# A bias added by VectorE from a table in every partition, in place of a matmul

**Profile.** The page is one execution under the profiler, slowest core; times in us unless marked ns, Lnnn a source line. Parts: engine busy times, 40 slices in busy tenths (PEclk is TensorE's granted clock), DMA queues, the critical chain, the costliest instruction groups (busy, mean ns, idle before and its releaser), DMA issues. The chain is left out here.

```text
span 459.4 us, 12043 instructions
## 1 busy us (share of the span) xinstructions
PE 350.0 (76%) x2936; PEld 289.9 (63%) x2937; DVE 288.2 (63%) x1270; ACT 248.9 (54%) x613; POOL 253.8 (55%) x298
## 2 busy tenths in 40 slices
PE   2264647465759899999998655999999999999700
PEld 1153646364735456666664425999999999999600
DVE  6823232333344878999997653777777767777547
ACT  0122121212241988898995432777777777777444
POOL 5777777777700002667667770566666566666600
PEclk9977765765798999999997557999999999999955
DMA  2165455555673000111111111333322322211078
GB/s 75 54 189 187 140 172 143 169 161 147 185 193 82 1 1 8 43 50 43 41 41 49 54 53 48 86 93 86 85 79 80 81 75 82 75 44 24 2 277 273
DMA packets 49898, 43.29 MB, mean 94 GB/s; under 512 B 7606, under 2 KB 45250, under 8 KB 49870
## 3 DMA queue, kind: packets, MB, share of 16 engines
q1 hardware_dynamic: 41710, 28.13, 21.0%
q0 software_dynamic: 8160, 14.84, 10.7%
HBM read 30.15 MB, written 14.81 MB: 98 GB/s over the span
## 5 line engine op out<-in xcount | busy, mean ns | idle before, releaser
L416 POOL DMA_INDIRECT results<-row_mem,pair_i x95 | 93.3, 983 | 67.9 <-issue 52.3
L379 POOL DMA_INDIRECT grams_mem<-in_L_tok_emb,ids x96 | 90.9, 947 | 33.2 <-issue 27.7
L654 PE MATMUL bank<-row_mem,att_mem 128*128 128x128 f32 x760 | 102.2, 278 | 0.0
L654 PEld LDWEIGHTS bank<-row_mem,att_mem 128*128 128x128 f32 x760 | 94.1, 195 | 0.1
L805 ACT ACTIVATE gramsT_mem<-bank,att_mem 128x128 f32<-128x128 f32 x190 | 59.3, 364 | 48.6 <-PE bank L654 48.6
L1180 DVE SCALAR_TENSOR_TENSOR gramsT_mem<-bank,att_mem,gramsT_mem 128x128 f32<-128x128 f32 x190 | 57.9, 346 | 42.5 <-ACT gramsT_mem L805 40.2
L407 POOL DMA_INDIRECT regions<-row_mem,slot x64 | 61.9, 968 | 28.0 <-issue 16.1
L668 PE MATMUL bank<-wd,gramsT_mem 128*128 x380 | 63.6, 290 | 0.0
L813 ACT ACTIVATE att_mem<-wgu_mem 128x516 f32 x95 | 60.0, 632 | 0.5 <-issue 0.4
L464 PE MATMUL bank<-ident,grams_mem 128*128 128x128 f32 x96 | 22.2, 395 | 44.7 <-DMA grams_mem<-in_L_tok_emb,ids 44.5
L668 PEld LDWEIGHTS bank<-wd,gramsT_mem 128*128 128x128 f32 x380 | 50.1, 192 | 1.5
(11 more groups left out here) (237 smaller groups left out, 588.7 us busy)
## 6 DMA issues: line engine op xcount, KB each, us to landing
grams_mem<-regions SPq DMA_DIRECT2D x95, 66.0 KB, 1.8
wgu_mem<-in_L_ffn_Wg SPq DMA_DIRECT2D x16, 256.0 KB
wgu_mem<-in_L_ffn_Wu SPq DMA_DIRECT2D x16, 256.0 KB
wd<-in_L_ffn_Wd SPq DMA_DIRECT2D x16, 256.0 KB
wgu_mem<-results SPq DMA_DIRECT2D x8, 512.0 KB, 6.8
regions<-pad_row SPq DMA_DIRECT2D x1, 2112.0 KB, 11.7
out_h<-h_all SPq DMA_DIRECT2D x8, 256.0 KB, 5.0
grams_mem<-in_L_tok_emb,ids POOLq DMA_INDIRECT x96, 2.7
```

Source lines behind the costliest of these rows:

```text
L379: pool.indirect_dma_start(grams[:, u, t, n, :], None, emb[n], bass.IndirectOffsetOnAxis(ap=ids[:, b * TPB + t, n:n + 1], axis=0))\
L416: pool.indirect_dma_start(results, bass.IndirectOffsetOnAxis(ap=pair_i[:, u, :], axis=0), yy[:, u % YR, :], None, bounds_check=NPAIR - 1, ...
L654: last = pe.matmul(bank[u % 2][:, c * P:(c + 1) * P], wr[:, u % WR, c * P:(c + 1) * P], xgT[:, u % 2, :], start=True, stop=True)
```

**Old kernel.**

| what | value |
|---|---|
| time, median of 3 runs (lowest to highest) | 463.96 us (460.05 to 464.08) |
| profiled execution: time, span | 461.23 us, 459.4 us |
| busy over the span: TensorE, VectorE, ScalarE, GpSimd | 350.0, 288.2, 248.9, 253.8 us |
| TensorE's granted clock, 320 to 400 us | 1.00 of full |
| first and last result scatter of GpSimd start at | 288.93 us, 436.28 us |
| store of pad rows by SyncE, 2112 KB | 11.7 us from issue to landing |
| VectorE's split of the bias (L920 to L927) | 20.00 to 22.15 us |

**Reference program.**

```python
H = 128; I = 256; E = 32; K = 2
probs = softmax(x @ Wgate + bgate, axis=-1)
router_w, sel = jax.lax.top_k(probs, K)
comb = (jax.nn.one_hot(sel, E) * router_w[..., None]).sum(axis=1)
def body(acc, xs):
    Wg_e, bg_e, Wu_e, bu_e, Wd_e, bd_e, w_e = xs
    h = silu(x @ Wg_e + bg_e) * (x @ Wu_e + bu_e)
    acc = acc + w_e[:, None] * (h @ Wd_e + bd_e)
    return (acc, None)
```

**Modification.** The bias matmul, its operands and their preparation go. VectorE adds the bias while it moves the result out of PSUM, from `bd_all`, in which each partition holds the bias rows of all 32 experts (16 KB a partition, 2 MB in all). One DMA fills it after attention's last matmuls. For its place in `att_mem`, the exponentials (`e_all`) move to `lg_all`, where they are computed in place, and the weight ring `wr` gets memory of its own. VectorE now loads the tile's expert into a register.

```diff
@@ -226,13 +226,13 @@
 
 
 
+        XR = 8
+        YR = 4
+        WR = 4
         GU = 2 * FF + 2 * FC
         wgu_mem = sb("wgu_mem", [P, NE * GU], F32)
         wgu = wgu_mem[:, :].rearrange("p (e n) -> p e n", n=GU)
         wd = sb("wd", [P, NE, FC, C], F32)
-        bias_f = sb("bias_f", [NE, 2 * FF + C], F32)
-        bias3 = sb("bias3", [3 * NE, C], BF16)
-        sel3 = sb("sel3", [3 * NE, NE], BF16)
         total = sb("total", [P, NE], BF16)
         count = sb("count", [P, NE], F32)
         ntile_i = sb("ntile_i", [P, NE], I16)
@@ -245,12 +245,10 @@
         mapc = sb("mapc", [P, 2], F32)
         mapf = sb("mapf", [P, 2], F32)
         tmap = sb("tmap", [1, 2 * P], I32)
+        wr = sb("wr", [P, WR, GU], F32)
         den = sb("den", [P, NT], F32)
         e2 = sb("e2", [P, NT], F32)
         w12 = sb("w12", [P, TOPK, NT], F32)
-        XR = 8
-        YR = 4
-        WR = 4
 
         pair_i = sb("pair_i", [P, XR, 1], U32)
         xg = grams_mem[:, 0:XR * ROW].rearrange("p (r c) -> p r c", r=XR)
@@ -266,11 +264,9 @@
         y_fin = wgu_mem[:, 0:NPAIR * C // P].rearrange("p (g t k c) -> p g t k c", g=NFG, k=TOPK, t=FG)
 
         late = att_mem[:, :].bitcast(F32)
-        e_all = late[:, 0:NT * NE].rearrange("p (t e) -> p t e", e=NE)
-        spare = NT * NE
-        wr = late[:, spare:spare + WR * GU].rearrange("p (r n) -> p r n", r=WR)
-        bias_r = late[0:NE, spare:spare + C]
-        bias_m = att_mem[0:NE, 2 * (spare + C):2 * (spare + C) + C]
+        bias_f = late[0:NE, 0:2 * FF]
+        bd_all = late[:, 0:NE * C].rearrange("p (e c) -> p e c", c=C)
+        e_all = lg_all[:, :, 0:NE]
 
         bank = [ctx.enter_context(nc.psum_tensor(f"bank{i}", [P, 512], F32)) for i in range(8)]
 
@@ -301,7 +297,6 @@
                 .then_inc(sem("wgate_in"), 16)
             sp.dma_start(bias_f[:, 0:FF], bg).then_inc(sem("bias_in"), 16)
             sp.dma_start(bias_f[:, FF:2 * FF], bu).then_inc(sem("bias_in"), 16)
-            sp.dma_start(bias_f[:, 2 * FF:], bd).then_inc(sem("bias_in"), 16)
 
             with sp.Fori(0, B) as b:
                 sp.wait_ge(sem("grams_used"), b + 1)
@@ -319,6 +314,9 @@
                 .then_inc(sem("pads_in"), 16)
 
 
+            sp.wait_ge(sem("attended"), B)
+            sp.dma_start(late[:, 0:NE * C], bd.rearrange("(a e) c -> a (e c)", a=1).to_broadcast([P, NE * C]))\
+                .then_inc(sem("bd_in"), 16)
             sp.wait_ge(sem("map_made"), 1)
             for w in range(RR):
                 sp.wait_ge(sem(f"rows_sent{w}"), 16 * TPB * TOPK * B // RR)
@@ -439,7 +437,7 @@
             pe.wait_ge(sem("identb_made"), 1)
             pe.wait_ge(sem("bp_split"), 1)
             pe.transpose(bank[5][0:3, 0:C // 2].bitcast(BF16), col3[:, 0, :], identb[:, :]).then_inc(sem("bp_turned"), 1)
-            pe.wait_ge(sem("bias_in"), 48)
+            pe.wait_ge(sem("bias_in"), 32)
             for c in range(2 * FC):
                 last = pe.transpose(bank[4][:, P + c * NE:P + (c + 1) * NE], bias_f[:, c * P:(c + 1) * P], ident[0:NE, 0:NE])
             last.then_inc(sem("bias_turned"), 1)
@@ -639,7 +637,6 @@
             keep_clock(FILL[4])
 
             pe.wait_ge(sem("map_made"), 1)
-            pe.wait_ge(sem("bias3_made"), 1)
             pe.wait_ge(sem("experts_in"), 16 * 3 * B)
             pe.wait_ge(sem("slot_read"), B)
 
@@ -662,12 +659,10 @@
                         pe.wait_ge(sem("hh_made"), i + 1)
                         pe.wait_ge(sem("y_made"), i - 1)
                     yb = bank[6 + w]
-                    pe.matmul(yb[:, 0:C], sel3[:, bass.ds(e, 1)].to_broadcast([3 * NE, P]),
-                              bias3[:, :], start=True, stop=False)
                     for c in range(FC):
                         last = pe.matmul(yb[:, 0:C], hhT[:, w, c * P:(c + 1) * P],
                                          wd[:, bass.ds(e, 1), c, :].rearrange("p a n -> p (a n)"),
-                                         start=False, stop=(c == FC - 1))
+                                         start=(c == 0), stop=(c == FC - 1))
                     last.then_inc(sem("y_out"), 1)
                 i = j + 2
                 if live(i, NTILE):
@@ -916,16 +911,6 @@
             dve.sem_inc(sem("setup_done"), 1)
             dve.sem_inc(sem("cols_made"), 1)
 
-            dve.wait_ge(sem("bias_in"), 48)
-            chain(dve.tensor_copy(bias3[0:NE, :], bias_f[:, 2 * FF:]))
-            chain(dve.tensor_tensor(bias_r[:, :], bias_f[:, 2 * FF:], bias3[0:NE, :], ALU.subtract))
-            chain(dve.tensor_copy(bias_m[:, :], bias_r[:, :]))
-            chain(dve.tensor_copy(bias3[NE:2 * NE, :], bias_m[:, :]))
-            chain(dve.tensor_tensor(bias_r[:, :], bias_r[:, :], bias_m[:, :], ALU.subtract))
-            chain(dve.tensor_copy(bias3[2 * NE:3 * NE, :], bias_r[:, :]))
-            for i in range(3):
-                chain(dve.tensor_copy(sel3[i * NE:(i + 1) * NE, :], identb[0:NE, 0:NE]))
-            dve.sem_inc(sem("bias3_made"), 1)
 
             dve.wait_ge(sem("projb_in"), 16)
 
@@ -1190,7 +1175,9 @@
 
                     q = (u - 3 - YR) % XR
                     after(dve, sem(f"y_sent{q}"), sent(i - YR, q))
-                    dve.tensor_copy(yy[:, w, :], bank[6 + w % 2][:, 0:C]).then_inc(sem("y_made"), 1)
+                    e = dve.value_load(tmap[0:1, bass.ds(i, 1)], min_val=0, max_val=NE - 1)
+                    dve.tensor_tensor(yy[:, w, :], bank[6 + w % 2][:, 0:C],
+                                      bd_all[:, bass.ds(e, 1), :].rearrange("p a c -> p (a c)"), ALU.add).then_inc(sem("y_made"), 1)
                 i = j + 1
                 if live(i, NTILE):
                     w = (u + 1) % XR
@@ -1202,6 +1189,7 @@
                         .then_inc(sem("pair_kept"), 1)
 
 
+            dve.wait_ge(sem("bd_in"), 16)
             steps(dve, -1, 7, 10, XR, NTILE + 2, expert_tile)
```

**Estimate beforehand.** TensorE was taken to set the pace in the 95 expert tiles, then a two-tile ring; 1.48 for 1.56 us a tile saves 7.6 us, with table DMA costing 0 to 1 us and bias split returning at most 0.5: 456.5 us, range 449.5 to 465.5.

**Effect.** The edit cost 2.1% of the run time.

With the change the kernel took 471.90 us, median of 4 runs (471.45 to 473.02); the kernel before took 462.93 us in the 4 runs on record beside it (460.05 to 464.08). The ratio is 1.0207, with a 95% interval from 1.0152 to 1.0262: slower, by 1.5 to 2.6%.

The account below looks back on a forecast made before the run.

Parts of the forecast that it names:

- The bias matmul's slot on TensorE, 0.13 us a tile, 11 to 12 us in all.: Expert tiles, TensorE: without the bias matmul's 0.13 us slot, about 1.44 us a tile, 11 to 12 us less over 95 tiles.
- The forecast of 7.6 us less: Expert tiles: 1.48 us a tile taken instead of 1.56 us, 95 x 0.08 = 7.6 us less.
- The addition costs what the copy did.: VectorE in each expert tile: the 0.28 us copy becomes an addition of the same size, about 0.29 us.
- The ring at 2.9 us for two tiles, 1.45 us a tile at best.: Expert tiles: gate and up matmuls, silu, product, copy or addition, turned-tile copy; 2.9 us per two tiles, 1.45 us each at best.
- "The register load should mostly run while VectorE still executes the product; if 0.1 us shows".: VectorE, ahead of the addition: load mostly hidden beneath the product; if 0.1 us shows, the ring gives 1.5 us a tile.
- The way to the other side, the load exposed for 0.4 us in each tile and 472 us.: Expert tiles: load drains VectorE, 0.4 us exposed; ring 3.3 us, 1.65 us a tile, 472 us; slower by over 1%: 0.14.
- The table's DMA, 0 to 1 us.: Ahead of the expert loop: the 2 MB load starts near 250 us, should land before tiles at 280 us; contention 0 to 1 us.

**Why the prediction was wrong.**

The forecast was 456.5 us, faster; the kernel took 471.9 us and is 2% slower, outside the range of 449.5 to 465.5 us. The main cause is the load of the expert's number into a register on VectorE's instruction queue. It left VectorE idle for 0.30 us in each tile, on the ring of dependences that sets the pace: gate and up matmuls, silu, product, addition, copy of a turned tile, and the gate and up matmuls two tiles on. With the load taken out of the changed kernel, and a fixed row of the table added, the time fell to 454.96 us; with the load kept and the row still fixed it was 468.28 us; with the same load put alone into the kernel before, it rose from 463.4 to 471.7 us.

**The bias matmul's slot on TensorE, 0.13 us a tile, 11 to 12 us in all.** The mechanism is right, the size too large. With no load on the ring most tiles' weight loads follow each other in 1.45 us, where they took 1.56 us with the bias matmul, but some of every eight take 1.52 to 1.58 us; why stays open. Over the whole loop a tile took 1.474 us without the load and 1.469 us with the copy of the turned tile ahead of it, instead of 1.556 us, so 7.7 to 8.2 us less. The forecast of 7.6 us less comes near this partly by luck: it took 1.48 us a tile from the ring, with something for the load in it, and these kernels have no load on the ring.

**The addition costs what the copy did.** Right. Without the load the addition from PSUM and the table took 0.281 us at the median, the copy 0.280 us. In the changed kernel it is recorded with 0.292 us, but so is the plain copy in the kernel before when a load stands ahead of it: the load does that, not the second operand.

**The ring at 2.9 us for two tiles, 1.45 us a tile at best.** Right. Without the load it reads 2.91 us in the trace, and it closes within 0.05 us. The changed kernel's ring reads 3.34 us with no slack, and 3.34 less 0.33 us of gap ahead of the addition and 0.08 us of lost overlap is 2.93 us.

**"The register load should mostly run while VectorE still executes the product; if 0.1 us shows".** This is the step that failed, as a mis-sized term. The load isn't one short read: on VectorE's queue it is a read of 0.34 us at the median (0.40 us in one tile looked at), register arithmetic of 0.05 and 0.19 us, an assertion of 0.02 us, and 0.06 us more to form the addition's address. And it starts late: in the tiles between 300 and 430 us the read began up to 0.25 us behind the product's start, never ahead of it. From the product's start to the addition's start that made 0.93 us, where it had been 0.53 us; 0.40 us showed, not 0.1 us. Half of it is 0.20 us for each tile of a ring of two, on a ring that had 1.45 us: about 1.65 us, as measured (1.653).

Most of the size could have been had before the run. ScalarE and TensorE load the same number in the kernel before, and the trace has those loads on their queues. TensorE's, at source line 660, read (count: duration ns min/median/max, first and last start us):

```profile
L660 PEldq TENSOR_LOAD <-tmap x95: 295/307/496, 285.1 to 432.3; - x95
L660 PEldq FUSED_REGOPS  x183: 42/151/168, 285.7 to 432.7; - x183
```

A read of 0.31 us, arithmetic of 0.04 and 0.15 us, an assertion of 0.02 us and 0.04 us for an operand's address are 0.56 us back to back, already more than the 0.53 us from the product's start to the copy's. The late start, the gaps between the pieces and the longer arithmetic on VectorE's queue made it 0.93 us. In the kernel before neither engine shows a price for its load: ScalarE's stands ahead of a wait that it has anyway, and TensorE's stands behind the eight gate and up matmuls. VectorE's stood between two instructions that had followed each other without a gap.

**The way to the other side, the load exposed for 0.4 us in each tile and 472 us.** It was named, with the right ring (3.3 us), pace (1.65 us) and time, and given too small a chance (0.14 for slower by over 1%). Only its wording was off: the load doesn't drain VectorE, as it runs while the product still executes; the queue, which works in order, is late with the next instruction. A row fixed in advance, which needs nothing of the load, still left the kernel at 468.3 us.

**The table's DMA, 0 to 1 us.** Right. 2,048 KB were issued at 252.4 us and landed in 8.5 us, long before the first tile at about 282 us. Of the 1.2 us by which the first tile came later, 1.1 us were there before it was issued, and the kernel with the copy of the turned tile ahead of the load, with the same DMA, began its first gate and up matmul at 281.9 us, against 281.7 us before. It costs nothing that these runs show.

**What gives the gain back.** The load's place matters more than the load. In the changed kernel VectorE did product, load, addition, copy of the turned tile. With the copy moved ahead of the load, and the load and the addition behind it, the kernel took 454.01 us, ratio 0.9796 (0.9756 to 0.9836). The load is still in every tile, but the copy, which TensorE waits for, no longer waits for it. This order shortened VectorE's own chain too, as the copy now fills time that the load had left bare; how much of the gain is due to which isn't shown. Loading ahead of the product, while VectorE waits for silu, wasn't tried.

**What to carry to other kernels.**

Before a register load is added to an engine, read what the same load takes on the queues of the engines that do it already, and put it as a serial term on the in-order queue at the place where it is written; VectorE's idle share of 28% in the kernel before said nothing about that place. Where an engine serves a ring, write first what the other engine waits for, and put the load and what hangs on it last. And when a resource is taken off the bottleneck, work out the next bound (here the ring, about 0.1 us a tile behind TensorE) before the new work is placed on it.

**What the runs showed of the hardware.**

- A register load in a loop cost 0.31 to 0.40 us of read in the tiles looked at, and 0.32 us around it, on VectorE's queue. The longer piece of its arithmetic took 0.190 us at the median in the changed kernel, where TensorE's and ScalarE's took 0.151 and 0.152 us in the kernel before for the same statement, a ratio of 1.25. The Trainium skill, page "Advanced Engine Details and Errata", section "Clock Domains", gives VectorE's sequencer 0.96 GHz and the others 1.2 GHz on trn2; the ratio of the two agrees with the 1.25 measured.
- The same page, section "Sequencer Loop", says that "Other engine instructions can be read & queued while ucode executes". The trace shows otherwise for a register load: with the load kept and the row fixed, the addition behind it needed nothing of the load and still began 0.89 us after the product, 0.28 us of it with VectorE idle. The measurement decides.
- The read was 0.402 us in a tile of the changed kernel and 0.307 us in one with the copy ahead of it (medians 0.342 and 0.305 us). Why it varies stays open.
